# Two adds in the joining of the graph attentions move from VectorE to GpSimd

**Trace summary.** The page is one execution under the profiler, slowest core; times in us unless marked ns, Lnnn a source line. Parts: engine busy times, 40 slices in busy tenths (PEclk is TensorE's granted clock), DMA queues, the critical chain, the costliest instruction groups (busy, mean ns, idle before and its releaser), DMA issues. The chain is left out here.

```text
span 8747.2 us, 71673 instructions
## 1 busy us (share of the span) xinstructions
PE 5755.5 (66%) x20790; PEld 3525.5 (40%) x20790; DVE 4214.4 (48%) x10631; ACT 1002.6 (11%) x2613; POOL 4134.9 (47%) x4069
## 2 busy tenths in 40 slices
PE   5342527664677667775933767747677777777499
PEld 4231414332564333334721444434444222433387
DVE  7233505667434444445221577676653466344511
ACT  1110100111120001002210012211001000100122
POOL 1665050764355654661644056601763466466133
PEclk9998755886787786556965588868888999655699
DMA  1010112332463332332721123311332466233365
GB/s 50 18 32 9 37 28 92 98 92 64 130 172 94 92 81 78 92 92 77 205 48 30 61 79 91 92 39 44 91 89 62 149 183 184 80 93 92 90 197 172
DMA packets 340392, 787.84 MB, mean 90 GB/s; under 512 B 96775, under 2 KB 197131, under 8 KB 325763
## 3 DMA queue, kind: packets, MB, share of 16 engines
q0 software_dynamic: 213504, 491.66, 21.9%
q1 hardware_dynamic: 126508, 291.60, 9.7%
HBM read 708.94 MB, written 77.24 MB: 90 GB/s over the span
## 5 line engine op out<-in xcount | busy, mean ns | idle before, releaser
L2094 PE MATMUL bank<-arena 128*125 128x256 f32 (+3 forms) x5824 | 2655.3, 564 | 1165.0 <-DMA arena<-TAB,arena 272.8
L2077 POOL DMA_INDIRECT arena<-TAB,arena x2080 | 1997.9, 961 | 1692.8 <-DMA TAB<-arena 705.8
L2094 PEld LDWEIGHTS bank<-arena 128*125 128x125 f32 x5824 | 1187.0, 243 | 2578.4 <-issue 906.8
L2138 DVE TENSOR_TENSOR arena<-bank,arena 125x256 f32 (+3 forms) x2912 | 1354.1, 465 | 1500.7 <-PE bank L2094 981.2
L2077 POOL DMA_INDIRECT arena<-TABa,arena x832 | 859.9, 1034 | 970.0 <-DVEq L138 593.6
L2117 DVE TENSOR_SCALAR arena<-arena 128x125 f32<-128x125 f32 x2080 | 632.8, 305 | 249.5 <-PE bank L2094 137.0
L1714 POOL DMA_INDIRECT REC<-arena x400 | 420.4, 1051 | 418.4 <-DVE arena L1932 298.4
L1319 POOL DMA_INDIRECT SUM<-arena x192 | 307.5, 1602 | 472.2 <-DVE arena L1537 413.8
L337 PE MATMUL bank<-arena 128*125 128x256 f32 (+4 forms) x1600 | 455.0, 433 | 107.2 <-DVE arena L715 36.8
L2266 POOL DMA_INDIRECT arena<-TERMa,arena x336 | 321.8, 958 | 422.8 <-DVEq L138 231.3
L1363 PE MATMUL bank<-arena 128*128 128x256 f32 x2048 | 465.2, 382 | 10.7 <-DVE arena L1522 4.9
(11 more groups left out here) (495 smaller groups left out, 5925.6 us busy)
## 6 DMA issues: line engine op xcount, KB each, us to landing
arena<-L_ffn_pack SPq DMA_DIRECT2D x32, 2054.0 KB
arena<-L_ffn_pack SPq DMA_DIRECT2D x64, 1026.0 KB
arena<-TAB,arena POOLq DMA_INDIRECT x2080
arena<-DLR SPq DMA_DIRECT2D x52, 500.0 KB
arena<-SLR SPq DMA_DIRECT2D x31, 500.0 KB
arena<-TABa,arena POOLq DMA_INDIRECT x832
TAB<-arena SPq DMA_DIRECT2D x20, 625.0 KB
arena<-L_ffn_b SPq DMA_DIRECT2D x96, 128.0 KB
```

The lines of the kernel that those rows point to most:

```text
L2077: e.indirect_dma_start(out=m.G[k % RING][:, 0:m.width], out_offset=None, in_=m.table[:, :], in_offset=bass.IndirectOffsetOnAxis(ap=eidx[:, ...
L2094: e.matmul(ps[0:P, 0:m.full], m.S[k % SRING], m.G[k % RING], start=True, stop=True).then_inc(*put("pass_p", m.g, "summed", k))
L2138: e.tensor_tensor(o, banks.of(m.g, "added", k)[0:P, 0:m.full], o, ALU.add).then_inc(*put("pass_v", m.g, "added", k))
```

**Timings so far.**

| | before |
|---|---|
| median of three runs | 8747.24 us (8741.77 to 8747.82) |
| the profiled execution's own time | 8748.92 us |
| span of the profiled execution | 8747.2 us |
| granted TensorE clock, mean | 0.77 |
| VectorE busy | 4214.4 us (48%) |
| GpSimd busy | 4134.9 us (47%) |
| TensorE matmul busy | 5755.5 us (66%) |
| ScalarE busy | 1002.6 us (11%) |

**Computes.**

```python
def _L0_gnn_ref(x, edge_index, W, att_src, att_dst, bias, gamma, beta):
    N, F, H, C = (3125, 256, 4, 64)          # layer 2: H, C = 8, 32
    ...
    alpha = jnp.exp(alpha - seg_max[dst])
    seg_sum = jax.ops.segment_sum(alpha, dst, num_segments=n)
    alpha = alpha / (seg_sum[dst] + 1e-16)
    msg = h[src] * alpha[:, :, None]
    out = jax.ops.segment_sum(msg, dst, num_segments=n)
    out = out.reshape(n, H * C) + bias
    mu = jnp.mean(out, axis=-1, keepdims=True)
    var = jnp.var(out, axis=-1, keepdims=True)
    out = (out - mu) * jax.lax.rsqrt(var + LN_EPS) * gamma + beta
    return out
```

**Patch.** GpSimd gets a function of its own for the joining. It first adds beta to the nodes `X`, in five chunks of five tiles, as soon as the parameters have landed; then it adds the bias to each tile of `a.out` once VectorE has divided it. VectorE's bias pass and its add of beta are taken out; its statistics wait for the biased tiles one by one, and its last add to `X` waits for the shifted chunk. The order in which beta, the scaled norm and `X` are summed differs.

```diff
+    def join_pool(e, a):
+
+        e.wait_ge(*of(a.g, "params"))
+        for t0 in range(0, T, 5):
+            xv = X[:, t0:t0 + 5, :]
+            e.tensor_tensor(xv, xv, bcast(a.be, 5), ALU.add).then_inc(*put("join_g", a.g, "shifted", t0 // 5))
+        for t in range(T):
+            e.wait_ge(*of(a.g, "divided", t))
+            e.tensor_tensor(a.out[:, t, :], a.out[:, t, :], a.bi, ALU.add).then_inc(*put("join_g", a.g, "biased", t))
+
     def join_dve(e, a):
...
         for t in range(T):
             o = a.out[:, t, :].rearrange("p (h c) -> p h c", c=C)
-            e.tensor_tensor(o, o, bcast(den[:, t, :], C, 2), ALU.mult).then_inc(*put("join_v"))
-        e.wait_ge(*last("join_v"))
-        for t in range(T):
-            e.tensor_tensor(a.out[:, t, :], a.out[:, t, :], a.bi, ALU.add).then_inc(*put("join_v", a.g, "biased", t))
+            e.tensor_tensor(o, o, bcast(den[:, t, :], C, 2), ALU.mult).then_inc(*put("join_v", a.g, "divided", t))
         norm_tiles_dve(e, a.g + "n", a.out, a.out, by=lambda t: (a.g, "biased", t))
         for t0 in range(0, T, 5):
             v, xv = a.out[:, t0:t0 + 5, :], X[:, t0:t0 + 5, :]
             for t in range(t0, t0 + 5):
                 e.wait_ge(*of(a.g + "n", "tile", t))
             settle(e, e.tensor_tensor(v, v, bcast(a.ga, 5), ALU.mult), "join_v")
-            settle(e, e.tensor_tensor(v, v, bcast(a.be, 5), ALU.add), "join_v")
+            e.wait_ge(*of(a.g, "shifted", t0 // 5))
             e.tensor_tensor(xv, xv, v, ALU.add).then_inc(*put("join_v", a.g, "joined", t0 // 5))
...
         r = rest(e, r + 1)
+        join_pool(e, gats[0])
         r = rest(e, r + 1)
...
         r = rest(e, r + 1)
+        join_pool(e, gats[1])
         r = rest(e, r + 1)
```

**After the run.** Change in run time: +0.15%.

| | before | after |
|---|---|---|
| median of 42 runs each | 8754.16 us | 8767.24 us |
| the profiled execution's span | 8747.2 us | 8770.1 us |
| VectorE busy | 4214.4 us | 4220.8 us |
| GpSimd busy | 4134.9 us | 4193.4 us |

The ratio is 1.0015, 95% interval 1.0010 to 1.0021: slower by 13.1 us, between 8.8 and 18.4 us. (In these 42 runs the kernel before has a median 7 us above that of its first three.)

A forecast was written before the change was run, and what follows sets the result against it. The prediction took VectorE to set the pace where the change acts. Per layer, 16 us removed, less 15 us lost during the shifts and 6 us behind the division, gave -5 us: 8757 us, range 8710 to 8784.

The forecast's parts named there:

- VectorE sets the pace: Both joinings: VectorE's bias pass (8.5 us) and add of beta (7.5 us) lie on the path, 16.0 us a layer.
- the two engines exclude each other: GpSimd's adds beside VectorE's two-input passes: both read pairs of SBUF operands and block each other, taken as likelier; 8757 us.
- they run freely: Both joinings, strongest way to the other side: no exclusion between VectorE and GpSimd, all 32 us gained, 8715 us.
- The shifts give back 15 us a joining: First two-input pass: VectorE loses 15 us a layer while GpSimd adds beta, at 3.0 us per 1280 elements.
- The biases run behind the division: After the division: the first 13 GpSimd bias adds (8 us) hold up the statistics, 6 us a layer after overlap.
- Strict alternation: Both joinings: the engines take turns tile by tile, up to 16 us worse a layer, 8779 us.
- The sum: Each joining: 16 - 15 - 6 = -5 us a layer, a loss, giving 8757 us.

**Why the prediction was right in its total and wrong in two of its terms.**

The main cause of the measured outcome: while GpSimd adds, VectorE's two-input instructions are held, so that the moved work stays on the path. In each joining the product pass grows from 8.47 to 19.75 us beside the shifts (GpSimd's adds of beta) and the division pass from 8.47 to 18.66 us beside the biases, +21.5 us, against 16.0 us of instructions, 16.1 with the gaps between them, that left VectorE. From the start of the product pass to the statistics of the norm that follows the joining it is 77.7 us instead of 72.4, +5.3 us a joining and 10.7 us for both; the kernel went from 8754.2 to 8767.2 us, 13.1 us (8.8 to 18.4).

- *VectorE sets the pace, and the 16.0 us a joining were on the path.* Right. With the passes free of GpSimd's adds they take 8.47 us each, one behind the other, and the next norm starts when they are through.
- *It is likelier that the two engines exclude each other than that they run freely, which would gain 32 us.* Right, and the rest hangs on it. With the shift alone moved, the product pass was 19.76 us though it waits for nothing from GpSimd. With work on unused SBUF in place of the adds, fills, which write only, left it at 8.47 us, and copies, which read, lengthened the division pass to 12.63 us. The Trainium skill, "SBUF — State Buffer", section "Who interferes with whom", says that an instruction of VectorE with two SBUF inputs contends with a GpSimd instruction that reads SBUF, not with one that only writes. By that rule both passes beside reads should stretch and the one beside fills should not; the traces agree, 19.76 and 12.63 us against 8.47. That one engine fully blocks the other, as the prediction also has it, is not so to the last: a division and a bias that take turns need 0.78 us, less than the 0.42 and 0.64 us that they show unhindered.
- *The shifts give back 15 us a joining.* Too much: 11.3 us. The mis-sized term has two parts. An add of 1280 elements took 2.63 us, not the 3.0 us scaled by length from a select instruction, so the five take 13.0 us; and VectorE is not stopped for all of that, it gets six tiles done in the 13.4 us beside them, one for each shift and one ahead.
- *The biases run behind the division, and the first 13 of them (8 us) hold up the statistics, minus overlap 6 us.* The sequence was wrong. After the first two divisions, which take 0.76 us together, the engines take turns at 0.78 us a tile, so the division pass itself grows by 10.2 us, and the statistics start with no wait behind it. With the bias alone moved the division pass was 18.66 us too, and the joining 10.2 - 8.5 = 1.7 us longer than before (74.1 us against 72.4).
- *Strict alternation would cost up to 16 us a joining.* Alternation is what happened, and it cost 5.3. The prediction does not work this figure out; it comes out if 15 us of shifts are given back and each of 25 tiles then takes a full division (0.42 us) and a full bias (0.6 us), 25.5 us for the pass instead of 8.5. Measured the pass is 18.66 us, 0.75 us a tile, where a bias that no division holds takes 0.64 us: most of a division's 0.42 us does not add to it.
- *The sum: 5 us a joining worse.* Measured 5.3, and by luck as far as its terms go: two errors cancel, 15 us instead of 11.3, and 6 instead of 10.2. The predicted 8757 us lay 10 us, 0.11%, above the median it started from; the kernel is 13.1 us, 0.15%, above before, which the record counts as the same. To that the prediction gave 0.27, and 0.40 to slower, though its own sum lay nearer to nothing than what was measured: the sum and the chances did not say the same.

What stays open: the 2.4 us between 10.7 and 13.1. The interval of the ratio is wide enough to hold it, so no cause is looked for.

**What to carry to other kernels.**

Before an elementwise pass moves from VectorE to an idle GpSimd, list what VectorE runs at that moment: beside two-input adds and multiplies a good part of what GpSimd does with SBUF reads is paid for, here 11.3 us for 13.0 us of long shifts, 10.2 us for 19.3 us of short biases and 4.2 us for 6.75 us of copies. Put such work beside statistics or reciprocals; fills cost the two-input passes nothing. Here the shift under the statistics turned a loss of 3.7 us a joining into a gain of 1.75. Each instruction of GpSimd lets one of VectorE through, and a long one may hold a tiny one of VectorE for most of its length, 2.17 us for one that takes 0.17.

**What the runs showed of the hardware that was not expected.**

- A held instruction of VectorE shows as busy, with a long duration and no wait: up to 2.67 us for a product tile that takes 0.41 us free. Look for a maximum far above the minimum of one form, not for idle time.
- With the shifts moved under the statistics, VectorE's TENSOR_SCALAR in float32 from SBUF to SBUF was held by GpSimd's adds as well: 2.17 instead of 0.17 us for 13 elements with a constant, and, with scalars from SBUF, 2.60 us for one of seven instructions where the median is 0.40 us, while BATCH_NORM_STATS2, its aggregation and RECIPROCAL were not. The Trainium skill, "SBUF — State Buffer", section "Who interferes with whom", names tensor_scalar among the operations that can enter a two-port mode and then contend with GpSimd; that they were held agrees with it. Whether either kind was in such a mode isn't shown, and for the second it is doubtful: its 0.33 us a tile is about the 0.34 us of the two-input add.
- GpSimd pays too: a shift took 2.63 us beside VectorE's products and 2.45 us beside its statistics and normalisation, a bias 0.82 us beside divisions and 0.64 us beside statistics.
